# Half of the attention messages of a graph layer made on ScalarE instead of VectorE

## The diff under test

ScalarE weighs heads 2 and 3: eight activations of 64 elements for each group (four tiles, two heads), each with the head's exponential as a per-partition scale. VectorE's multiply covers heads 0 and 1 only. The matmul waits for both. ScalarE does its messages ahead of the exponentials of the next group.

```diff
+    DVE_HEADS = 2
...
+        msg_act = sem("msg_act")
...
             def sums(i, b):
                 pe.wait_ge(msg_ok, i * BUF + (b + 1))
+                pe.wait_ge(msg_act, i * BUF + (b + 1))
...
+            def weigh_last_heads(i, b):
+                act.wait_ge(e_exp[b], LEAD + i + 1)
+                for u in range(UG):
+                    for h in range(DVE_HEADS, NH):
+                        row = G2[b][:, u, h * DH:(h + 1) * DH]
+                        last = act.activation(row, row, ACT.Copy, scale=G2[b][:, u, D + h:D + h + 1])
+                last.then_inc(msg_act, 1)
...
             def act_round(i, last):
                 for b in range(BUF):
+                    weigh_last_heads(i, b)
                     if b < 3 or not last:
                         exponentials(i + (b + 1) // BUF, (b + 1) % BUF)
...
             def messages(i, b):
                 dve.wait_ge(e_exp[b], LEAD + i + 1)
-                g4 = G2[b][:, :, 0:D].rearrange("p u (h d) -> p u h d", d=DH)
-                w4 = G2[b][:, :, D:AGG].unsqueeze(3).to_broadcast([P, UG, NH, DH])
+                n = DVE_HEADS
+                g4 = G2[b][:, :, 0:n * DH].rearrange("p u (h d) -> p u h d", d=DH)
+                w4 = G2[b][:, :, D:D + n].unsqueeze(3).to_broadcast([P, UG, n, DH])
                 dve.tensor_tensor(g4, g4, w4, ALU.mult).then_inc(msg_ok, 1)
```

## What the kernel has to compute

```python
def _gat_forward(x, W, a_l, a_r, edge):          # NHEAD = 4, OUT_F = 64
    row, col = edge
    h = (x @ W).reshape(n, NHEAD, OUT_F)
    hl = jnp.sum(a_l * h, axis=-1)
    hr = jnp.sum(a_r * h, axis=-1)
    e = leaky_relu(hl[row] + hr[col])
    e_max = segment_max(e, row)
    ee = jnp.exp(e - e_max[row])
    att = ee / segment_sum(ee, row)[row]
    msg = att[:, :, None] * h[col]
    return segment_sum(msg, row).reshape(n, NHEAD * OUT_F)
```

## The kernel as it stood

| | us |
|---|---|
| time of the kernel, median of 3 executions | 3584.53 |
| lowest and highest of the 3 | 3582.08, 3586.15 |
| span of the profiled execution | 3581.3 |
| busy in the span: PE, PEld (weight loads) | 2459.3, 1810.3 |
| DVE (VectorE), ACT (ScalarE), POOL (GpSimd) | 1821.8, 736.8, 1918.9 |
| in the stretch 2700 to 2900 of the aggregation: POOL busy with gathers | 147.58 |

### Profiler output for the unedited kernel

One profiled execution on the slowest core, in us unless ns is written; L12 is line 12 of the kernel. 1 busy time (PEld: TensorE's weight loads), 2 busy tenths in 40 slices (PEclk: granted clock), 3 DMA queues, 4 the chain that ended last, 5 costly groups with the idle time before them and its releaser, 6 DMA issues.

```text
span 3581.3 us, 45523 instructions
## 1 busy us (share of the span) xinstructions
PE 2459.3 (69%) x11359; PEld 1810.3 (51%) x11360; DVE 1821.8 (51%) x4933; ACT 736.8 (21%) x1364; POOL 1918.9 (54%) x2360
## 2 busy tenths in 40 slices
PE   0274770055555540997478888878888877999999
PEld 0131220034343340664278888866666665777776
DVE  4939991045555561443356666666666665222121
ACT  0265990000000020221300000001111112333333
POOL 0687777777777705001377777778888881000000
PEclk9987995566877755998699999987777778999999
DMA  1170000045333402113300000023333332000000
GB/s 54 63 303 13 1 1 1 6 147 162 101 101 101 97 8 104 60 61 117 104 4 2 2 2 2 2 63 89 89 88 88 90 89 24 8 0 7 7 7 7
DMA packets 125646, 203.63 MB, mean 57 GB/s; under 512 B 50842, under 2 KB 86320, under 8 KB 122160
## 3 DMA queue, kind: packets, MB, share of 16 engines
q0 software_dynamic: 70592, 124.38, 13.9%
q1 hardware_dynamic: 55024, 78.93, 6.3%
HBM read 147.80 MB, written 55.38 MB: 57 GB/s over the span
## 4 chain that ended last, share of the span: by engine, by line
POOL 45%; PE 24%; issue 18%; DVE 5%; DMA 5%; DVEq 1%; ACT 1%; POOLq 1%; SPq 1%; ACTq 0%
POOL arena L530 11%; POOL hre L530 10%; PE bank L798 10%; POOL sorted_edges L547 10%; POOL work L530 9%; PE bank L826 5%; PE bank L753 3%; PE bank L738 2%; POOL routed_nodes L574 1%; POOL stage L523 1%; DMA sorted_edges<-stage_r,stage_p 1%; PE bank L689 1%; DMA work<-relation_table,stage 1%; DMA work<-routed_outputs,place_x 1%; POOL pause L526 1%
## 5 line engine op out<-in xcount | busy, mean ns | idle before, releaser
L689 PE MATMUL bank<-work 128*128 128x256 f32 x832 | 310.4, 539 | 411.1 <-DMA work<-relation_table,stage 407.9
L530 POOL DMA_INDIRECT arena<-gat_table,stage x416 | 455.4, 1095 | 110.2 <-issue 95.2
L547 POOL DMA_INDIRECT sorted_edges<-stage_r,stage_p x392 | 420.6, 1073 | 113.5 <-issue 112.3
L689 PEld LDWEIGHTS bank<-work 128*128 128x128 f32 x832 | 215.1, 271 | 506.1 <-issue 397.8
L530 POOL DMA_INDIRECT hre<-hr_table,stage x416 | 401.2, 964 | 120.4 <-issue 112.7
L530 POOL DMA_INDIRECT work<-relation_table,stage x416 | 396.8, 954 | 118.8 <-issue 108.2
L883 PEld LDWEIGHTS bank<-ident,hre 128*128 128x128 f32 x3328 | 442.3, 193 | 14.9
L883 PE MATMUL bank<-ident,hre 128*128 128x128 f32 x3328 | 442.9, 277 | 0.0
L910 PE MATMUL bank<-arena 128*128 128x260 f32 x832 | 340.5, 552 | 117.6 <-DVE work L1725 115.6
L1638 DVE TENSOR_REDUCE tmx<-bank 128x4 f32<-128x512 f32 x416 | 273.6, 686 | 212.5 <-PE bank L883 212.5
L910 PEld LDWEIGHTS bank<-arena 128*128 128x128 f32 x832 | 199.7, 268 | 217.2 <-DVE work L1725 150.0
(11 more groups left out here) (236 smaller groups left out, 3861.9 us busy)
## 6 DMA issues: line engine op xcount, KB each, us to landing
relation_table<-work SPq DMA_DIRECT2D x25, 1024.0 KB, 3.9
arena<-in_L_ffn_W_dram SPq DMA_DIRECT2D x16, 512.0 KB, 4.7
routed_nodes<-work SPq DMA_DIRECT2D x29, 256.0 KB, 2.5
work<-routed_nodes SPq DMA_DIRECT2D x58, 128.0 KB, 2.0
routed_outputs<-work SPq DMA_DIRECT2D x58, 128.0 KB, 1.7
work<-relation_table,stage POOLq DMA_INDIRECT x416, 2.8
hre<-hr_table,stage POOLq DMA_INDIRECT x416, 2.3
arena<-gat_table,stage POOLq DMA_INDIRECT x416, 2.8
```

The lines of the kernel that those rows point to most:

```text
L530: pool.indirect_dma_start(dest[c][u], None, table, bass.IndirectOffsetOnAxis(ap=stage[:, at:at + 1], axis=0)).then_inc(arrived[c], 16)
L547: pool.indirect_dma_start(sorted0, bass.IndirectOffsetOnAxis(ap=stage_p[:, b, u:u + 1], axis=0), stage_r[:, b, u, :], None).then_inc(sc_do ...
L689: mm = pe.matmul(bank[2 * b + u // 2][:, (u % 2) * D:(u % 2 + 1) * D], S[b][:, u, :], G[b][u], start=True, stop=True)
```

## Forecast, written ahead of the run

GpSimd's row gathers were taken to bound the aggregation; the shorter VectorE multiply would save 0.27 us per group, x 104 = 28 us, with ScalarE's 2.0 us per group not reaching GpSimd. Predicted 3557 us, range 3538 to 3580 us.

## Measured

| | us, median | lowest to highest |
|---|---|---|
| kernel before | 3583.31 | 3580.93 to 3586.15 |
| changed kernel | 3798.39 | 3797.12 to 3800.13 |

The ratio is 1.06, with a 95% interval of 1.0585 to 1.0615: 215.1 us slower, where about 28 us faster was forecast. Divided by the 104 groups of four edge tiles this is 2.07 us per group.

The account below looks back on a forecast made before the run.

Parts of the forecast that it names:

- what sets the pace before: Attention-layer aggregation: GpSimd's row gathers set the pace, 398.0 of 540 us busy; multiply stretches them, 55 us excess.
- The predicted 28 us: Aggregation: halving VectorE's multiply shortens gathers, estimated 0.27 us per group, x 104 groups = 28 us saved.
- about half of the groups are hit: Aggregation: in about half the groups a gather is caught at its start by VectorE's multiply, then waiting 0.53 us less.
- the price of ScalarE's work: ScalarE in the aggregation: eight activations of 64 elements at 0.25 us each, 2.0 us per group.
- the later messages would not reach GpSimd: Aggregation: messages complete 0.8 to 1.5 us later, but this should not reach GpSimd's gathers.
- the 18 us: Aggregation buffers: the next gather into the same buffer comes three groups, 18 us, later.
- The other side: Activations nearer 0.5 us; loop exponential, ScalarE messages, matmul, buffer release sets the pace; near 3615 us; slower 0.10.
- the 31 us named: Growth if the ScalarE, matmul and buffer-release loop set the pace: 0.3 us per group, ending near 3615 us.

## Review

### Why the prediction was wrong

The prediction was 3557 us; the change measured 3798.39 us, 215 us more than before.

**Right: what sets the pace before.** It said that GpSimd's gathers bound the aggregation and that they are stretched while VectorE's message multiply runs. With the multiply halved and nothing given to ScalarE, so that heads 2 and 3 were left unweighted, the kernel took 3552.4 us against 3585.9 us, and the mean gather fell from 1102 to 1035 ns. The predicted 28 us measured 33 us: 28 us are the gathers (416 x 0.067 us), 4 us the copies of their indices, which fell from 239 to 200 ns (x 104). That about half of the groups are hit was a guess, and it held: from 2420 to 2920 us of the kernel before 42 gathers in 83 groups took over 1.7 us, with the multiply halved none. The page "SBUF — State Buffer" of the Trainium skill, section "SBUF: two separate sides", describes an exclusive port pair shared by VectorE and GpSimd, held for a whole instruction, that a VectorE operation with two SBUF inputs takes against a GpSimd operation that reads SBUF. The trace before agrees as far as the delay goes: a gather that began 0.21 us into the 1.22 us multiply ended 0.82 us after it, with 1.83 us instead of 0.95. That the issue of a gather counts as such a read is not shown by any run here.

**Right: the price of ScalarE's work.** Eight activations of 64 elements were put at 2.0 us, and the changed kernel shows them at 2.00 us.

**Wrong: that the later messages would not reach GpSimd.** The prediction counted when one group's messages are complete, against the 18 us until its buffer is refilled, and took them for 0.8 to 1.5 us late. The 18 us were too many: in the kernel before, one multiply ended at 2773.87 us, the sums of its group at 2777.86, and the next gather into that buffer began at 2785.16, which is 11.3 and 7.3 us. But that is still room for 1.5 us. The step failed because it counted a latency and left out the order of ScalarE's queue. The weighing of group k+1 was placed behind ScalarE's copy of the turned targets of group k+3, the one-hot matrices that TensorE has transposed. TensorE does these transposes after the sums of group k, and the sums now wait for the weighing of group k. On this path nothing of one group overlaps the next any more: two rounds of this loop took 8.92 and 7.64 us (3.83 or 3.73 us sums, 1.51 or 0.79 for the small matmuls that fetch the target nodes' values, 0.95 or 0.49 transposes, and 2.63 copy and weighing), the stage ran at 8.1 us per group instead of 6.0, and GpSimd waited 200.8 us in 720 us for buffers where its opening copy had waited 0.5 us in 540 us before.

**The main cause is this order: eight activations behind a copy that waits for TensorE.** With the same eight activations moved ahead of the copy, directly behind their exponentials, and nothing else changed, the kernel took 3551.7 us instead of 3798.4. With the old place kept and all weighing back on VectorE (one activation on a single column in its stead) it took 3590.1 us, so it takes place and work together. One half of the weighing, in the old place, took 3671.1 us: 1.22 us less per group, of which 0.95 us is what four activations fewer took off the loop.

The Trainium skill says on its page "TensorE: Matmul & The Clock Gate", section "Architectural detail: the array is 16× 32×32, not 1× 128×128", that ScalarE's and VectorE's queues are strict first in, first out. The trace agrees: the exponentials of the next group were done at 2706.00 us, and their weighing stood until 2712.94 behind the copy, which waited 6.45 us.

**The other side was named, with a wrong condition.** It was a loop through ScalarE, matmul and buffer release, for which the activations would have to take 0.5 us each, at 3615 us. The loop came with activations of 0.25 us, it closed through the copy and not through the release of buffers, and it cost seven times the 31 us named. The error came from looking for a longer duration where the diff had put a new wait into an ordered queue.

**The clock followed the loop, and by estimate made most of the loss.** The prediction had no term for it. The granted clock in the stage fell from 0.73 to 0.75 before to 0.64, while TensorE idled about 2.6 us in every group ahead of the sums; with the weighing moved it rose to 0.82 to 0.84. The slower of the two rounds above is 1.28 us longer than the faster, nearly all of it in the matmuls for the target nodes' values and the transposes, which took about twice as long at the lower level. The sums ran at the lower level (granted clock 0.50, 1.2 GHz) for nearly all their time in both rounds, the small matmuls of the faster one at the upper (1.00, 2.4 GHz) (stretch, its length, busy us of PE, PEld, DVE, ACT, POOL, granted clock, DMA share, GB/s; the sums of the slower round, then the sums and the small matmuls of the faster one):

```profile
2706.13:2709.96 3.83, 3.83 (x10) 3.06 (x10) 1.02 (x2) 0.00 (x0) 1.34 (x2) 0.50 0.31 93
2715.05:2718.78 3.73, 3.73 (x11) 2.99 (x11) 1.12 (x2) 0.00 (x1) 1.31 (x1) 0.53 0.24 73
2718.78:2719.57 0.79, 0.79 (x10) 0.79 (x10) 0.00 (x0) 0.00 (x0) 0.38 (x2) 1.00 0.00 0
```

What a round would take with TensorE at the upper level throughout can be estimated from the kernel before, where such sums ran at a granted clock of 1.00:

```profile
2707.38 0.60 PE L910 MATMUL bank<-arena 128*128 128x260 f32 x2
...
2710.07 1.98 PE L910 MATMUL bank<-arena 128*128 128x260 f32 x6 [2.09 <-DVE work L1725]
```

Eight of them take at most 2.6 us, as the six were held up by VectorE's additions in between. The estimate is then 2.63 + 2.6 + 0.79 + 0.49 = 6.5 us at most, against 8.1 measured and 6.0 before. So about 1.6 of the 2.1 us that a group lost, or more, hang on the lower level, and at most 0.5 us, some 50 us of the 215, on the loop alone. No run had this order and work with the clock held up; whether the loop would then have set the pace at all stays open.

### What to carry to other kernels

When work moves to an engine with much idle time, write down that engine's queue with what each instruction waits for, across the steps of the software pipeline: a prefetching instruction for step k+3 that waits for another engine becomes a gate for everything behind it. If the other engine's instruction stands behind a consumer of the moved work, a loop closes, and its period is the sum of its parts, whatever the busy shares say. If TensorE's part of it runs between waits, look at its granted clock too: a loop that looks barely longer than the pace of before can become much longer by it, as the estimate above has it here. Put what the present consumer needs ahead of what a later step prefetches; here that alone turned 6.0% slower into 1.0% faster.

### What the runs showed of the hardware

A VectorE operation slows GpSimd without any semaphore between them: 0.53 us less of multiply per group made the group 0.32 us shorter (33.4 us / 104). The delay goes by the end of the VectorE operation: a gather that began during the 1.22 us multiply ended 0.82 us after it, and in the changed kernel a gather that began 0.20 us into the 0.69 us multiply (2715.09 us) took 1.31 us and ended 0.82 us after it too.

TensorE's granted clock in the stage was 0.73 to 0.75 before and 0.82 to 0.84 once the gathers were shortened and no loop had closed, with or without ScalarE's messages (0.83 and 0.82 with the multiply halved alone). I had not expected this of a change that left TensorE's work as it was.
